# Decoder layer: the transfer of the turned row maxima issued from ScalarE's queue instead of the sync engine's

### What is the reference?

```python
x = x + self_attention(layernorm(x))            # 16 query heads of 16, one key/value head, causal, 128 tokens x 16 batches
x = x + cross_attention(layernorm(x), ctx)      # 32 heads of 8, axial rotary positions
x = x + mixture(layernorm(x))                   # 16 experts, top 4, and a shared expert

# in both attentions, per batch
scores = jnp.einsum('bqhd,bkhd->bhqk', q, k) / HEAD_DIM ** 0.5
attn = softmax(scores, axis=-1)
out = jnp.einsum('bhqk,bkhd->bqhd', attn, v)
```

### What was edited?

The transfer of `mT`, in both attentions, is taken out of the sync engine's list and put into ScalarE's, right behind the copy that writes `mT`, with a wait of ScalarE for its own copy. Its source, target and semaphore stay the same.

```diff
@@ self attention
     def sync(sp, c):
-        b = c + 1
-        if there(b):
-            sp.wait_ge(mT_out, b + 1)
-            sp.dma_start(qa[HD_A:P:32, b % SL], mT[:, b % 2, :]).then_inc(mrow_in[b % 2], 16)
         b = c + 4
         if there(b):
             sp.wait_ge(qkv_out, b + 1)
@@
             if b >= 2:
                 act.wait_ge(mrow_in[b % 2], 16 * (b // 2))
             nc.scalar.copy(mT[:, b % 2, :], s1[0:UH, 0, 0:P]).then_inc(mT_out, 1)
+            act.wait_ge(mT_out, b + 1)
+            act.dma_start(qa[HD_A:P:32, b % SL], mT[:, b % 2, :]).then_inc(mrow_in[b % 2], 16)
         exps(c, 1)
@@ cross attention
             sp.dma_start(ctx[:, b % 2, :], io["ctx"][b]).then_inc(ctx_in[b % 2], 16)
-        b = turned(c)
-        if b is not None:
-            sp.wait_ge(mT_out, b + 1)
-            sp.dma_start(qk[HD_B:P:32, b % SL, :, 0, :], mT[:, b % 2, :]).then_inc(mrow_in[b % 2], 16)
         b = batch(c + 5)
@@
             if b >= 2:
                 act.wait_ge(mrow_in[b % 2], 16 * (b // 2))
             nc.scalar.copy(mT[:, b % 2, :], s1[0:NH_B, 0, 0:P]).then_inc(mT_out, 1)
+            act.wait_ge(mT_out, b + 1)
+            act.dma_start(qk[HD_B:P:32, b % SL, :, 0, :], mT[:, b % 2, :]).then_inc(mrow_in[b % 2], 16)
         exps(c, 1)
```

### Where does the old version spend its time?

How to read it: one execution, slowest core, us unless ns; L and a number is a source line. 1 busy time by engine, 2 the same in 40 slices (tenths; PEclk the granted TensorE clock), 3 DMA queues, 4 the chain that set the end, 5 groups by cost and what they waited for, 6 DMA issues and landing times. The chain is left out here.

```text
span 741.9 us, 18365 instructions
## 1 busy us (share of the span) xinstructions
PE 676.2 (91%) x6839; PEld 518.7 (70%) x6839; DVE 380.0 (51%) x814; ACT 287.3 (39%) x646; POOL 326.9 (44%) x421
## 2 busy tenths in 40 slices
PE   4799999878899999999975899899999999999997
PEld 3667777546778787878753487667777777777885
DVE  3546654335456666656516799743222222222678
ACT  1445555331234445454441722133333333333321
POOL 2347744341211213121003533377777777776332
PEclk9979999886569999999995999989999999999998
DMA  7000000001111111111005792033333333332871
GB/s 208 15 10 11 12 10 14 13 15 21 25 22 34 29 32 30 31 32 26 18 4 174 203 245 78 7 100 100 102 105 102 107 100 101 106 103 84 281 257 43
DMA packets 49556, 55.85 MB, mean 75 GB/s; under 512 B 8462, under 2 KB 43776, under 8 KB 49472
## 3 DMA queue, kind: packets, MB, share of 16 engines
q1 hardware_dynamic: 39124, 33.16, 16.8%
q0 software_dynamic: 7584, 20.72, 8.7%
q10 hardware_dynamic: 2764, 0.80, 0.5%
HBM read 34.34 MB, written 14.55 MB: 66 GB/s over the span
## 5 line engine op out<-in xcount | busy, mean ns | idle before, releaser
L1552 PE MATMUL s<-wx,routed_out 128*128 x316 | 108.6, 467 | 0.3 <-issue 0.3
L1405 DVE TENSOR_TENSOR routed_out<-s,routed_out 128x176 f32<-128x176 f32 x79 | 26.9, 341 | 141.7 <-ACT routed_out L1252 141.6
L736 ACT ACTIVATE b_pt<-s 128x1024 f32<-128x1024 f32 x64 | 63.5, 1020 | 79.6 <-PE s L788 79.6
L1193 POOL DMA_INDIRECT slot_rows<-stage,dest x79 | 78.0, 987 | 28.4 <-issue 19.2
L1166 POOL DMA_INDIRECT routed_in<-normed_rows,token x79 | 78.1, 989 | 26.3 <-issue 20.1
L1571 PE MATMUL last<-wx,routed_out 88*128 x316 | 81.5, 380 | 0.6 <-DVE routed_out L1410 0.6
L718 DVE TENSOR_REDUCE b_mx<-s 128x8 f32<-128x1024 f32 x32 | 39.2, 1224 | 72.9 <-PE s L833 72.9
L1552 PEld LDWEIGHTS s<-wx,routed_out 128*128 128x128 f32 x316 | 54.5, 192 | 18.2 <-issue 1.6
L1174 POOL TENSOR_TENSOR h_full<-h_full,silu_gate 128x512 f32<-128x512 f32 (+1 forms) x24 | 34.7, 1447 | 68.2 <-ACT h_full L1233 68.2
L1571 PEld LDWEIGHTS last<-wx,routed_out 88*128 88x128 f32 x316 | 53.6, 190 | 5.7 <-issue 1.4
L680 POOL TENSOR_TENSOR b_rot<-b_by_cos,b_by_sin 128x256 f32<-128x256 f32 x16 | 12.3, 769 | 98.7 <-DVE b_by_cos L705 90.9
(11 more groups left out here) (271 smaller groups left out, 1410.5 us busy)
## 6 DMA issues: line engine op xcount, KB each, us to landing
wx<-slot_rows SPq DMA_DIRECT2D x16, 512.0 KB, 8.8
b_qk<-b_rot SPq DMA_DIRECT2D x128, 32.0 KB
wx<-in_w_gate SPq DMA_DIRECT2D x4, 528.0 KB
wx<-in_w_up SPq DMA_DIRECT2D x4, 528.0 KB
wx<-in_w_down SPq DMA_DIRECT2D x4, 528.0 KB
x_sb<-in_x SPq DMA_DIRECT2D x4, 512.0 KB, 6.3
normed_rows<-stage SPq DMA_DIRECT2D x4, 512.0 KB, 3.9
out<-x_sb SPq DMA_DIRECT2D x16, 128.0 KB, 3.5
```

The source lines that it names most:

```text
L736: nc.scalar.activation(pt[:, c % 2, u].rearrange("p h q -> p (h q)"), s2[:, u].rearrange("p a n -> p (a n)"), ACT.Exp, scale=HD_B ** -0.5) ...
L1193: nc.gpsimd.indirect_dma_start(out=slot_rows[:, :], out_offset=bass.IndirectOffsetOnAxis(ap=dest[:, n:n + 1].bitcast(U32), axis=0), in_=ys ...
L1552: last = nc.tensor.matmul(s2[:, n % 2, 0, 0:2 * FE], xT[:, n % 2, P * k:P * k + P], wx[:, bass.ds(e, 1), 2 * FE * k:2 * FE * k + 2 * FE].r ...
```

### How long did it take before?

| | |
|---|---|
| median of 3 runs | 741.63 us (733.63 to 742.22) |
| the profiled execution, its own time | 743.71 us |
| its span in the profile | 741.9 us |
| mean granted TensorE clock | 0.938 of full speed |
| TensorE busy | 676.2 us, 91% |
| ScalarE busy | 287.3 us, 39% |
| VectorE busy | 380.0 us, 51% |
| the sync engine's queue q1 | 39124 packets, 33.16 MB, 16.8% of the span of 16 DMA engines |
| ScalarE's queue q10 | 2764 packets, 0.80 MB, 0.5% |
| copies to `mT`, self attention | 16, from 30.0 to 153.6 us |
| copies to `mT`, cross attention | 16, from 185.3 to 373.2 us |

### What was expected?

From about 20 to 390 us TensorE was taken to bound the kernel, running its matmul groups in order. The sum was 741.6 + 6.4 (cross attention) + 0.5 (self attention), about 748.5 us, range 740 to 756.

### What happened to the run time?

New time over old: 1.0409, so slower.

| | before | after |
|---|---|---|
| median of 10 runs | 736.74 us (731.67 to 742.22) | 769.37 us (761.56 to 781.32) |
| ratio, 95% interval | | 1.0409 (1.0354 to 1.0465) |
| the profiled execution: time, span | 743.71 us, 741.9 us | 771.26 us, 769.5 us |
| its mean granted TensorE clock | 0.938 | 0.906 |
| TensorE busy | 676.2 us | 700.5 us |

The changed kernel is slower by 4.1%. The profiled execution of the kernel before was one of its slowest, so the two profiles differ by 27.6 us and not by 32.6. TensorE runs the same 6839 matmuls, but is busy 24 us longer.

What follows compares the result with a forecast made beforehand.

Steps and rivals of the forecast that it cites:

- The transfer gains nothing from another queue: Both attentions: sync already issues it 0.26 us after the copy starts (cross), or matmuls need it several microseconds later (self).
- An issue blocks ScalarE for 0.54 us, and the second exponential is 0.7 us late: ScalarE, both attentions: it waits for its own copy, then spends 0.54 us issuing; second exponential starts about 0.7 us later.
- The 0.15 us that the prediction allowed for the signal to TensorE: Cross attention: exponential ends near 268.6, about 0.15 us for the signal, so output transposes start near 268.8.
- TensorE loses 0.4 us in each pair of cross steps and doesn't get it back: Cross attention: output transposes wait for the late exponential, 0.4 us lost; the rest hangs behind them in TensorE's order.
- The self attention absorbs the delay, but for 0 to 1.5 us: Self attention: 1.04 us of slack before the transposes absorbs the 0.7 us; 0 to 1.5 us lost through later copies.
- Sixteen such steps make 6.4 us, and that is the price: Cross attention: the 0.4 us loss occurs in sixteen steps, adding 6.4 us to the kernel.
- 0.7 us per step at the most: Cross attention: 0.7 us lost in all cross steps would give 753 us; with no loss near 741.
- Nothing behind 390 us is touched: Kernel after about 390 us, behind where the change acts: no time change claimed.
- The sum starts from 741.6 us: Whole kernel: starting time of 741.6 us, to which the forecast losses were added.
- The additions alone, 6.9 us: Both attentions: losses added to the starting time, 6.4 us for cross and 0.5 us for self.
- The strongest way to the other side: Both attentions: longer ScalarE blocking, or 0.7 us in each of 32 steps, 22 us, giving 764 us; slower chance 0.11.

### Why was the prediction wrong?

The prediction was 748.5 us with a range of 740 to 756. The kernel took 769.37 us, against 736.74 us before.

**The main cause of the outcome** is TensorE's clock in the cross attention. ScalarE's issue of 0.54 us, ahead of the second exponential, makes TensorE idle for 0.41 us in every other step, and with these gaps TensorE drops from 2.4 to 1.2 GHz, twice in the profiled execution, where before it held 2.4 GHz from 218 to 383 us. The numbers: the mean granted clock went from 0.948 to 0.908, and with the same delay but spare transposes in the gaps it was 0.940 and the kernel took 752.3 us in the mean, against 770.0 without them and 737.5 before the change. Span times clock stayed at 697.5 and 697.7 us. That product is only a rough guide: among the executions of the kernel before it was 695.0 in the six with a clock of 0.942 or less and 698.8 in the ten with 0.953 or more, so its standing still does not mean that the gaps cost nothing in themselves. In the profiled executions the last thirteen pairs of steps of the cross attention (from 218 to 373 us before) grew by 23.3 us, of which 4.4 us are ten pairs longer by 0.44 us, and 18.9 us the three pairs that ran partly or wholly at half clock; 5.4 us more came behind them, where the clock was down already, and 1.1 us less ahead of them.

Step by step:

- *The transfer gains nothing from another queue.* Borne out. With the issue from ScalarE, but behind the exponential, the thirteen pairs took 154.73 us, with the sync engine's 154.80. The Trainium skill ("DMA: Bandwidth & Descriptors", section "Issuing engines are not separate DMA queues") says that transfers issued by different engines end up on the same DMA engines, and that issuing from several engines saves only the time of the issue itself. These two numbers agree.
- *An issue blocks ScalarE for 0.54 us, and the second exponential is 0.7 us late.* Borne out: the issue took 0.54 us, and the exponential started 0.91 us after the copy and not 0.14, so 0.77 us later. The 0.15 us that the prediction allowed for the signal to TensorE is what the trace shows between the end of the exponential (287.91) and the transposes (288.06).
- *TensorE loses 0.4 us in each pair of cross steps and doesn't get it back.* Borne out: 0.41 us of idle time, and pairs of 12.54 us for 12.10.
- *The self attention absorbs the delay, but for 0 to 1.5 us.* Borne out. A full step went from 7.98 to 8.11 us, and with the change made only there the kernel took 736.80 us, ratio 1.0026 (0.996 to 1.0093).
- *Sixteen such steps make 6.4 us, and that is the price.* Here it failed. The sum took the gap as lost time only, with TensorE as fast behind it as before. The size was right for that part: 0.44 us in a pair, 7.0 us in sixteen (an estimate). The clock was no term of the sum at all, nor was it in the range, which allowed 0.7 us per step at the most. What the runs showed in its place is that three pairs at half clock alone grew by 18.9 us. Yet the page before gave a warning: this clock does not stay up in all of the attentions. Its two lines, in 40 slices of 18.5 us:

```profile
PE   4799999878899999999975899899999999999997
PEclk9979999886569999999995999989999999999998
```

The clock is down to 6, 5 and 6 tenths from 167 to 223 us, after TensorE was busy to 8, 7 and 8 tenths from 130 to 185 us, and at 5 again at the end of the attentions. The prediction used the full-clock stretch as if its clock were given.
- *Nothing behind 390 us is touched.* Failed for the same reason: from the last copy to the end the kernel took 374.1 us for 368.7, the first 10 us of it at a clock of 0.50 where it was 1.00.
- *The sum starts from 741.6 us.* That was the median of three executions; ten gave 736.74, so the start was 4.9 us too high. The additions alone, 6.9 us, were further off than the total: 32.6 us were measured.
- The strongest way to the other side was priced at 764 us, 5 us under the outcome, but by another mechanism (0.7 us lost in each of 32 steps of both attentions). With the change in the cross attention alone the kernel took 768.38 us, so that mechanism is not what happened.

**How the cause was isolated.** The delay without the queue (a spare copy of 0.62 us on ScalarE, the transfers left on the sync engine) made TensorE idle for 0.29 us per pair and gave 752.35 to 791.51 us at clocks of 0.927 down to 0.876; so the delay costs without the queue, though in the one execution of it that was profiled, the fastest, the clock held through the pairs and was lower only behind them. The queue without the delay (the issue behind the exponential) gave 746.30 us, with the clock at 1.00 through the pairs. And the delay with its gaps filled, three spare transposes around the scores in the odd steps and one in the even, gave 751.21 us at clocks of 0.929 to 0.949, though TensorE had more to do and the pairs were as long as in the changed kernel at full clock. With only the 0.41 us gap filled, by transposes of the identity, four executions lay between 747.23 and 770.11 us, so that filling did not hold the clock reliably; the thorough one also filled gaps of 0.23 and 0.27 us that the kernel before has, and transposed weights. The Trainium skill ("TensorE: Matmul & The Clock Gate", section "Part 1: The HAM clock gate") states that a hardware monitor sets TensorE's clock to full or half by how busy it has lately been, and its section on a second failure mode, "psum-queue depth-cycling", that frequent short idles between groups of matmuls can make the clock swing between the two. The drops seen here, from 1.00 to 0.50 in stretches where TensorE's longest idle time was 0.46 us, agree.

**What stays open.** Why the clock falls in one pair and holds in the next eight, which look alike, was not found: with the change in the cross attention alone the first two falls came at other places, while the last came in the same pair. With one and the same kernel, the one with the spare copy, the mean clock went from 0.927 to 0.876 between executions. The kernel that issues behind the exponential keeps 9 us over the one before, outside of the thirteen pairs, and the one with filled gaps 14.8 us, of which the delay of the pairs explains about 7.

### What carries over to other kernels?

Before a DMA issue is moved to a compute engine, look at what stands behind it on that engine's list: here 0.54 us ahead of an exponential cost 33 us, nearly all of it where TensorE waits for that exponential at once (the cross attention) and nothing measurable where it has other work first (the self attention: 736.80 us). Behind the exponential, where the issue overlaps, it cost about 9. Where TensorE bounds the kernel, price a new gap twice, once as its own length (7 us in all here) and once as what TensorE loses if its clock goes to half (some 4 to 7 us in each pair of steps that it struck). The clock line of the page and the windows of the stretch tell where the kernel already loses its clock. And when a kernel's time moves more than its waits explain, compare the granted clocks first, and span times clock as a rough guide.

### What did the runs show of the hardware?

- TensorE dropped from 2.4 to 1.2 GHz in steady work with idle times of 0.46 us and less. The five drops in the pairs of two traces came within 1.7 us behind an idle time of 0.41 us. In the changed kernel two drops struck three pairs: one took 18.59 us for 12.54, and the last two 16.00 and 18.14 us for the 10.75 and 10.96 of before. The second drop lasted beyond the last copy: the stretch behind it ran at 0.50, where before it was at 1.00.
- Useless TensorE work can pay: spare transposes took the changed kernel from 770.0 to 752.3 us in the mean, at a mean clock of 0.940 for 0.908.
- One kernel can lose very different amounts to the clock. With 0.29 us of idle time in each pair, four executions ran from 752.35 us (clock 0.927) to 791.51 us (0.876).
- A DMA issue behind an activation overlapped it on the same engine: it began at 280.57 us and took 0.54 us, while the exponential ran from 280.44 to 281.45. Issued ahead of the exponential, it held it back by 0.77 us.
